# Row lengths summed on chip, key rows cleared by ScalarE and VectorE, layer weights gathered

## The diff under test

The lengths now arrive by one broadcast load. Four products with an accumulated sum pick each partition's own numbers out of it on VectorE. ScalarE clears key tiles 0 and 1 in 16 pieces each, with `keep` as the scale, and VectorE clears tile 2; Pool clears none. The layer's weights are no longer loaded whole and selected by eight products and seven sums on Pool: eight indirect gathers fetch each partition's row from DRAM.

```diff
+        "batch": np.stack([p // BACK, HALF + p // BACK, p // NWR, b], 1),
+        "row8": (NSUB * t)[:, None],
...
-                sp.dma_start(l1w[rows, :, :], l1_wT).then_inc(got_l1, 16)
...
-            def clear_written(dst, tile, got):
...
-                g.tensor_tensor(rows, rows, keep[0:n, tile, :].unsqueeze(2).broadcast_to([n, BLOCK, P]), ALU.mult).then_inc(old_ready, 1)
...
-            clear_written(kg, 2, got_kg)
-            clear_written(kg, 0, got_kg)
...
-            clear_written(kg, 1, got_kg)
-
-            pool.wait_ge(subj_ready, 1)
-            pool.wait_ge(got_l1, 16 * 2 * BT)
-            for n in range(NSUB):
-                hot = subj[:, :, n:n + 1].broadcast_to([P, NTILE, T])
-                w = l1w[:, n, :].unsqueeze(1).broadcast_to([P, NTILE, T])
-                link(g.tensor_tensor(wsel[:, :, :] if n == 0 else wtmp[:, :, :], hot, w, ALU.mult))
-                if n:
-                    link(g.tensor_tensor(wsel[:, :, :], wsel[:, :, :], wtmp[:, :, :], ALU.add))
+
+            pool.wait_ge(which_ready, 1)
+            for n in range(NTILE):
+                g.indirect_dma_start(out=wsel[:, n, :], out_offset=None, in_=l1_wT.rearrange("t s d -> (t s) d"),
+                                     in_offset=bass.IndirectOffsetOnAxis(ap=which[:, n:n + 1], axis=0)).then_inc(got_weights, 16)
...
                 if n == 0:
+                    pool.wait_ge(got_weights, 16 * NTILE)
...
-            dve.wait_ge(got_lens, 80)
+            dve.wait_ge(got_lens, 16)
+            dve.wait_ge(iota_ready, 1)
...
-            v.tensor_scalar(c_i[:, :], lens_i[:, 2:4], BLOCK - 1, None, ALU.bitwise_and)
-            v.tensor_scalar(first_i[:, :], lns("entry"), 4, None, ALU.arith_shift_right)
             link(pick_tile(lns("all"), 0))
             link(v.tensor_scalar(ui[:, :], ktile[:, 0:NTILE], cst("t16"), None, ALU.add))
-            v.tensor_copy(c_p[:, :], c_i[:, :]).then_inc(c_ready, 1)
-            v.tensor_tensor(slot[:, :], cst("slot"), first_i[:, :], ALU.add)
-            v.tensor_copy(kv_t[:, :], lns("token"))
+            for k in range(4):
+                v.scalar_tensor_tensor(hit[:, B * k:B * k + B], iota[:, 0:B], C[:, COLS["batch"][0] + k:COLS["batch"][0] + k + 1], lns("all"),
+                                       ALU.is_equal, ALU.mult, accum_out=kv_p[:, k:k + 1])
             link(v.tensor_scalar(ua[:, :], ui[:, :], BLOCK - 1, None, ALU.bitwise_and))
+            link(v.tensor_copy(kv_pi[:, :], kv_p[:, :]))
...
+            v.tensor_scalar(c_i[:, :], kv_pi[:, 2:4], BLOCK - 1, None, ALU.bitwise_and)
+            link(v.tensor_scalar(first_i[:, :], kv_pi[:, 0:NROW], 4, None, ALU.arith_shift_right))
+            link(v.tensor_tensor(slot[:, :], cst("slot"), first_i[:, :], ALU.add))
+            v.tensor_copy(c_p[:, :], c_i[:, :]).then_inc(c_ready, 1)
             permutation(0)
...
+            v.tensor_scalar(which[:, :], ktile[:, NTILE:], cst("row8"), None, ALU.add).then_inc(which_ready, 1)
...
                 if h == 0:
                     choose(range(4, NTILE))
+                else:
+                    dve.wait_ge(got_kg[2], 16)
+                    dve.wait_ge(keep_ready, 2)
+                    rows = kg[0:NENT, 2, :].rearrange("p (o d) -> p o d", o=BLOCK)
+                    v.tensor_tensor(rows, rows, keep[0:NENT, 2, :].unsqueeze(2).broadcast_to([NENT, BLOCK, P]), ALU.mult).then_inc(old_ready, 1)
...
-            act.dma_start(lens_i[0:NENT, 2:3], kv_lens.unsqueeze(1).broadcast_to([B, NWR]).unsqueeze(2)).then_inc(got_lens, 16)
-            for tile in range(2):
-                act.dma_start(lens_i[:, tile:tile + 1], kv_lens[HALF * tile:HALF * tile + HALF].unsqueeze(1).broadcast_to([HALF, BACK]).unsqueeze(2)).then_inc(got_lens, 16)
-            act.dma_start(lns("token"), kv_lens.unsqueeze(0).broadcast_to([BT, B]).unsqueeze(2)).then_inc(got_lens, 16)
...
+            def clear_written(tile, os):
+
+                for o in os:
+                    rows = kg[:, tile, P * o:P * o + P]
+                    a.activation(rows, rows, ACT.Copy, scale=keep[:, tile, o:o + 1]).then_inc(cleared, 1)
+
+            act.wait_ge(keep_ready, 2)
+            act.wait_ge(got_kg[0], 16)
+            clear_written(0, range(0, 5))
             copy_q(0)
+            root_k(1)
+            clear_written(0, range(5, 10))
             copy_q(1)
-            root_k(1)
+            clear_written(0, range(10, BLOCK))
             square_q(0)
-            take_turned(range(0, turns.index(("product", 0, 3)) + 1))
-            act.wait_ge(*took(turns.index(("product", 0, 3))))
+            k1, last_product = turns.index(("k", 1, 0)), turns.index(("product", 0, 3))
+            take_turned(range(0, turns.index(("k", 0, 0))))
+            act.wait_ge(got_kg[1], 16)
+            clear_written(1, range(0, 8))
+            take_turned(range(turns.index(("k", 0, 0)), turns.index(("rows", 1, 0))))
+            clear_written(1, range(8, BLOCK))
+            take_turned(range(turns.index(("rows", 1, 0)), k1))
+            act.wait_ge(*took(last_product))
             square_q(1)
...
-                    pe.wait_ge(old_ready, {2: 1, 0: 2, 1: 3}[tile])
+                    if tile == 2:
+                        pe.wait_ge(old_ready, 1)
+                    else:
+                        pe.wait_ge(cleared, BLOCK * (tile + 1))
```

More of the change, by code:

```diff
@@ L96 @@
 CONST, COLS = shape_constants()
-LENS = {"entry": (0, NROW), "token": (NROW, NROW + 1), "all": (NROW + 1, NROW + 1 + B), "subject": (NROW + 1 + B, NROW + 1 + 2 * B)}
+LENS = {"all": (0, B), "subject": (B, 2 * B)}
 def build(nc, x, table, kv_lens, subjects, biasT, w_qkvT, w_oT, q_gain, k_gain, k_blocks, v_blocks, l1_wT, const,
@@ L154, in build @@
         mtmp = kT[:, :, :].rearrange("p b n -> p (b n)")
-        l1w = sb("l1w", [P, NSUB, T])
         l1b = sb("l1b", [P, NSUB])
@@ L158, in build @@
         wsel = sb("wsel", [P, NTILE, T])
-        wtmp = sb("wtmp", [P, NTILE, T])
         wbd = sb("wbd", [P, NTILE, P])
@@ L173, in build @@
         first_i = sb("first_i", [P, NROW], I32)
+        kv_p = sb("kv_p", [P, 4]); kv_pi = sb("kv_pi", [P, 4], I32)
         c_i = sb("c_i", [P, 2], I32); c_p = sb("c_p", [P, 2])
         slot = sb("slot", [P, NROW])
-        kv_t = sb("kv_t", [P, 1])
+        kv_t = kv_p[:, 3:4]
+        which = sb("which", [P, NTILE], I32)
         pick = sb("pick", [P, 2 * NTILE, BT])
@@ L224, in build @@
         tok_counts_done, old_same_ready, seq_ready = sem("tok_counts_done"), sem("old_same_ready"), sem("seq_ready")
-        coddv_ready = sem("coddv_ready")
+        coddv_ready, cleared, which_ready, got_weights = sem("coddv_ready"), sem("cleared"), sem("which_ready"), sem("got_weights")
         old_ready, fresh_ready, tail_mask_ready = sem("old_ready"), sem("fresh_ready"), sem("tail_mask_ready")
@@ L411, in _ @@
             gather(kg, kc, 1, got_kg)
-            def clear_written(dst, tile, got):
-                n = rows_of[tile]
-                pool.wait_ge(got[tile], 16)
-                rows = dst[0:n, tile, :].rearrange("p (o d) -> p o d", o=BLOCK)
-                g.tensor_tensor(rows, rows, keep[0:n, tile, :].unsqueeze(2).broadcast_to([n, BLOCK, P]), ALU.mult).then_inc(old_ready, 1)
             pool.wait_ge(keep_ready, 2)
@@ L500, in _ @@
             v.memset(heat[:, :], 0.0).then_inc(heat_ready, 1)
-            link(v.memset(lens_i[NENT:P, 2:3], 0))
             dve.wait_ge(got_early, 16)
-            dve.wait_ge(got_lens, 80)
+            dve.wait_ge(got_lens, 16)
+            dve.wait_ge(iota_ready, 1)
             def pick_tile(numbers, at):
@@ L532, in block_ids @@
                                               accum_out=ids[0:n, tile:tile + 1])
-            dve.wait_ge(iota_ready, 1)
+            v.tensor_scalar(c_i[:, :], kv_pi[:, 2:4], BLOCK - 1, None, ALU.bitwise_and)
+            link(v.tensor_scalar(first_i[:, :], kv_pi[:, 0:NROW], 4, None, ALU.arith_shift_right))
+            link(v.tensor_tensor(slot[:, :], cst("slot"), first_i[:, :], ALU.add))
+            v.tensor_copy(c_p[:, :], c_i[:, :]).then_inc(c_ready, 1)
             permutation(0)
@@ L686, in pick_biases @@
                 dve.wait_ge(subj_ready, 1)
-                dve.wait_ge(got_l1, 16 * 2 * BT)
+                dve.wait_ge(got_l1, 16 * BT)
                 bt = hit[:, P:P + NTILE * NSUB].rearrange("p (n s) -> p n s", n=NTILE)
@@ L837, in _ @@
             main_mask(1)
-            take_turned(range(turns.index(("product", 0, 3)) + 1, early - 2))
+            take_turned(range(k1, early - 2))
             act.wait_ge(qss_ready, 2)
```

## The computation

```python
B, T, D = 32, 32, 256; H, G, HD = 8, 4, 32; BLOCK, WINDOW, NBLK = 16, 128, 257
q, k, v = x @ Wq.T, x @ Wk.T, x @ Wv.T              # split into heads
q, k = rope(rms(q, q_norm_scale), pos), rope(rms(k, k_norm_scale), pos)
pos = kv_lens[:, None] + arange(T)
blk = take_along_axis(block_tables, pos // BLOCK)   # tables may name one block twice
k_blocks = k_blocks.at[blk, :, pos % BLOCK, :].set(k)
v_blocks = v_blocks.at[blk, :, pos % BLOCK, :].set(v)
k_all, v_all = k_blocks[block_tables], v_blocks[block_tables]
allowed = (kpos <= pos) & (kpos > pos - WINDOW)
x = x + softmax(where(allowed, q @ k_all.T * SCALE, -inf)) @ v_all @ Wo.T
w, b = weights[subjects], bias[subjects]            # 8 sets of 32x32 and of 32
x = x + einsum('bct,bcd->bdt', x, w) + b[:, :, None]
```

## Where the time went without the edit

| what | value |
|---|---|
| time, median of 3 | 139.02 us (138.16 to 139.04) |
| profiled execution: time, span | 139.33 us, 137.5 us |
| mean granted TensorE clock | 0.863 |
| busy: TensorE, VectorE, ScalarE, Pool | 109.3, 89.2, 68.5, 75.7 us |
| chain that ended last: TensorE, issue, VectorE, ScalarE, Pool | 48, 18, 17, 11, 4% |
| busy from 31 to 52 us (21 us): TensorE, VectorE, ScalarE, Pool | 11.91, 20.76, 7.60, 20.04 us |
| granted clock from 31 to 52 us | 0.63 |
| busy from 76 to 137.5 us (the loop), TensorE | 53.98 us |
| first weights (`wT`) issued by SyncE | 3.58 us |
| ScalarE's exponentials in the loop, 128x176 | 430 ns each |

### Its profile

The page is one execution under the profiler, slowest core; times in us unless marked ns, Lnnn a source line. Parts: engine busy times, 40 slices in busy tenths (PEclk is TensorE's granted clock), DMA queues, the critical chain, the costliest instruction groups (busy, mean ns, idle before and its releaser), DMA issues.

```text
span 137.5 us, 3835 instructions
## 1 busy us (share of the span) xinstructions
PE 109.3 (80%) x1484; PEld 86.5 (63%) x1484; DVE 89.2 (65%) x272; ACT 68.5 (50%) x225; POOL 75.7 (55%) x113
## 2 busy tenths in 40 slices
PE   6930399998029929999993769999999999999962
PEld 6920399886029819998891637776656665666630
DVE  0000928959999997798094566658787878787331
ACT  0400065169042052042649797767877879687310
POOL 4500684769989999810006086775555656564400
PEclk9998579999755555799999975579999999999999
DMA  2763029999910003699999970000011002000211
GB/s 38 255 179 114 6 41 274 260 397 392 380 57 2 0 0 111 212 291 228 308 224 217 204 125 3 5 0 7 0 56 30 0 7 76 5 2 5 76 43 38
DMA packets 13590, 16.05 MB, mean 117 GB/s; under 512 B 2084, under 2 KB 11780, under 8 KB 12868
## 3 DMA queue, kind: packets, MB, share of 16 engines
q1 hardware_dynamic: 11984, 9.92, 28.3%
q0 software_dynamic: 800, 5.77, 12.7%
q10 hardware_dynamic: 788, 0.12, 0.5%
HBM read 11.87 MB, written 3.93 MB: 115 GB/s over the span
## 4 chain that ended last, share of the span: by engine, by line
PE 48%; issue 18%; DVE 17%; ACT 11%; POOL 4%; DVEq 0%; ACTq 0%; POOLq 0%
PE PB L1092 7%; ACT xboth L853 6%; PE PB L888 5%; DVE qsw L606 5%; PE PB L1058 4%; PE PB L922 4%; PE PB L972 4%; PE PB L1054 3%; PE PB L1076 3%; PE PB L1003 3%; PE PB L1082 3%; PE PB L977 3%; PE PB L1044 2%; POOL xboth L479 2%; PE PB L901 2%
## 5 line engine op out<-in xcount | busy, mean ns | idle before, releaser
L479 POOL TENSOR_TENSOR xboth<-xboth,rden 128x352 f32<-128x352 f32 x32 | 24.1, 772 | 23.1 <-DVE rden L706 23.1
L853 ACT ACTIVATE xboth<-kg,low 128x176 f32<-128x176 f32 x64 | 27.5, 430 | 11.1 <-DVE low L700 11.1
L700 DVE CUSTOM_DVE_ANT_0 kg<-PB,mask,rqS 128x176 f32<-128x176 f32 x64 | 21.5, 391 | 0.5 <-PE PB L1044 0.4
L713 DVE COPY xboth<-PB 128x512 f32<-128x512 f32 x16 | 11.1, 691 | 14.0 <-PE PB L1058 14.0
L972 PE MATMUL PB<-kv,mask 64*128 64x128 f32 (+1 forms) x96 | 9.2, 369 | 6.4 <-ACT kv L789 6.4
L1058 PE MATMUL PB<-ident,xboth 128*128 128x128 f32 x64 | 13.0, 295 | 0.0
L972 PEld LDWEIGHTS PB<-kv,mask 64*128 64x128 f32 (+1 forms) x96 | 8.7, 264 | 6.8 <-ACT kv L789 6.8
L1044 PE MATMUL PB<-kT,qT 32*64 32x176 f32 (+2 forms) x384 | 10.7, 308 | 2.4 <-ACT qT L292 2.4
L1054 PE MATMUL PB<-ident,xboth 128*128 128x128 f32 x32 | 10.6, 330 | 2.1 <-POOL xboth L479 1.4
L853 ACT ACTIVATION_READ_ACCUMULATOR xboth<-kg,low 128x1 f32 x64 | 11.9, 186 | 0.0
L418 POOL TENSOR_TENSOR kg<-kg,keep 128x2048 f32<-128x2048 f32 (+1 forms) x3 | 11.0, 3664 | 0.0
(11 more groups left out here) (179 smaller groups left out, 254.7 us busy)
## 6 DMA issues: line engine op xcount, KB each, us to landing
window_v<-vg SPq DMA_DIRECT2D x4, 512.0 KB, 4.0
vg<-window_v SPq DMA_DIRECT2D x4, 512.0 KB, 7.6
v2t<-scratch_v SPq DMA_DIRECT2D x8, 192.0 KB, 7.2
xn<-in_x SPq DMA_DIRECT2D x2, 512.0 KB, 5.6
scratch_v<-vg SPq DMA_DIRECT2D x2, 384.0 KB, 3.2
out<-xn SPq DMA_DIRECT2D x3, 256.0 KB, 2.1
wT<-in_w_qkvT SPq DMA_DIRECT2D x1, 512.0 KB, 10.7
tab<-in_table SPq DMA_DIRECT2D x2, 128.5 KB, 7.6
```

The lines of the kernel that those rows point to most:

```text
L479: nc.gpsimd.tensor_tensor(pr, pr, rden[:, n, 2 * j:2 * j + 2].unsqueeze(2).broadcast_to([P, 2, NPOS]), ALU.mult).then_inc(normed, 1)
L700: v.tensor_tensor_reduce(masked[:, n % 3, g, :], PB[:, g, 0:NPOS], mask[:, n, P * (g % 2):P * (g % 2) + NPOS], rqS[:, n, g:g + 1], 3e38, A ...
L713: v.tensor_copy(pT[:, n % 2, 0:512], PB[:, 4, :]).then_inc(p_main_ready, 1)
L853: a.activation(prob[:, n % 3, g // 2, SECOND * (g % 2):SECOND * (g % 2) + NPOS], masked[:, n % 3, g, :], ACT.Exp, scale=-1.0, bias=low[:, ...
```

## Expected

It took the opening's wait for lengths, then warm-up and first weights, and Pool's hold on VectorE as bounds; 7 + 5.7 + 3.8 + 1 - 2.4 - 1.5 - 1.5 = 12, rounded to 11, gave 128 us, range 122.5 to 132.5.

## Timing with the edit

Faster: a run takes 9.0% less time than it did.

| | before | after |
|---|---|---|
| time, median of 10 | 139.03 us (137.86 to 141.19) | 126.62 us (125.06 to 127.72) |
| ratio, 95% interval | | 0.9098 [0.9044, 0.9151] |
| profiled execution: time, span | 139.33, 137.5 us | 126.73, 124.9 us |
| mean granted TensorE clock | 0.863 | 0.928 |
| busy: TensorE, VectorE, ScalarE, Pool | 109.3, 89.2, 68.5, 75.7 us | 105.2, 81.5, 77.7, 61.9 us |

The account below looks back on a forecast made before the run.

Parts of the forecast that it names:

- a sum of 12: Whole kernel: 7 + 5.7 + 3.8 + 1 - 2.4 - 1.5 - 1.5 = 12 us gained, rounded down to 11 for collisions.
- The opening: Start to first projections: lengths near 5 us for 13.72, TensorE then bound by warm-up and first weights; about 7 us gained.
- the bound named: Ahead of the first projections: the warm-up's end and the first weights, landing near 14.3 us, against projections begun at 21.87.
- Pool against VectorE: VectorE's key work: without Pool's clears 5.7 + 3.8 us come back, about 1 us more from the selection leaving Pool.
- The 1 us for the weight selection: VectorE's key work: about 1 us more comes back as the layer's weight selection leaves Pool.
- VectorE's clear: Key tile 2: VectorE takes over the 96-row clear, 2048 elements, at a cost of about 2.4 us.
- The 1.5 us charged for Pool's rotary tables: Rotary stage: Pool's tables now fall beside VectorE's and cost perhaps 1.5 us.
- TensorE's new wait: TensorE waits for VectorE's clear and for q copies behind ScalarE's root, at 1 to 2 us.
- ScalarE's clears and Pool's gathers: 32 ScalarE pieces, about 8 us, mostly fit idle time before TensorE's turns; eight gathers of about 1.3 us before 72 us.
- The loop: Attention loop: unchanged, shifting as a whole, with no gain counted.

## Afterwards

### Why the prediction was right, and where its sum was off

**What was measured.** The change took the kernel from 139.03 to 126.62 us, 12.4 us. The main cause is the opening, in which VectorE starts on the lengths 9.46 us earlier: with the lengths changed alone the kernel took 131.57 us, 7.5 less. Taking the key clears off Pool, beside whose long products VectorE's stood still, was worth 4.5 us more (127.06 with both; 4.0 by the ratios), and gathering the weights 0.4 us (126.62), or 0.5 when done alone (138.57), neither well clear of the noise. The forecast was 128 with a range of 122.5 to 132.5, from a sum of 12.

**The opening, forecast at 7 us.** The prediction had the lengths land near 5 us and TensorE bound next by its warm-up and by the first weights near 14.3. VectorE began on them at 4.26 for 13.72, and TensorE turned x at 8.18, right behind the warm-up, for 16.07. The projections began at 14.44 for 21.87, a lead of 7.43. The wait that ended last before them was another one, though: TensorE waited 1.79 us for VectorE, which had waited 2.55 us for Pool to get past two gathers. So the bound named was not the last one, and the time was nearly the same by luck; the trace of the new kernel shows no landing of the weights, so how close they were stays open. In the profiled execution 1.7 us of the lead went again by VectorE's first rotary product, most of it as the projections ran at 0.60 of the clock between 14 and 18 us; in two variants with the same opening that stretch ran at 1.00, and the product started 1.6 and 1.7 us earlier.

**Pool against VectorE, forecast at 5.7 + 3.8 + 1 us.** Right in mechanism: VectorE's products stood still while Pool multiplied key rows beside them. The product that took 6.00 us takes 0.35, the pair that took 4.59 takes 0.75. That it is Pool's activity and not a wait for its results was shown by adding to the new kernel three Pool products that nobody reads: the products were slow again, 6.10 and 4.16 us, and the time rose by 11.1 us to 137.73. That this is nearly the old time is chance, as ScalarE and VectorE still did the clears there. DMA traffic is ruled out: between 26 and 30 us the new kernel moves 415 GB/s, more than the 389 of the old one during its slow product, and VectorE's products run at their usual pace. The 1 us for the weight selection measured 0.4 to 0.5. VectorE's clear cost 2.29 us for the 2.4 forecast. The 1.5 us charged for Pool's rotary tables beside VectorE's was not needed: Pool began its tables at 27.45 us, after VectorE had done with its own, and the one VectorE product beside them took 0.82 us for 0.68.

**The step that was mis-sized: TensorE's new wait, forecast at 1 to 2 us.** VectorE's lead over the old kernel grew from 5.75 us at the first rotary product to 14.30 at the first value merge. TensorE's was only 10.15 at its next stage, so 4.15 us went where 1.5 were counted. TensorE has four groups of matmuls that turn the old keys of tile 2, the one VectorE clears, and add the new keys. Three of them used to run during VectorE's hold-up or right behind it; now all four wait for the clear, 4.98 us idle, and take 6.69 us at 0.50 of the clock. The old kernel ran them at that level too, but had only the last, 1.8 us, left behind VectorE's final product. Moving the clear and two ScalarE copies earlier cut the wait to 1.28 us (1.71 more before the last group), kept the clock at 1.00 in that stretch, and gave 121.44 us, 5.2 us below the change as made, of which up to 1.6 may be the clock of the opening. So the prediction counted the wait, but not that all four groups would stand behind it at the lower clock.

**ScalarE's clears and Pool's gathers, forecast to fit into idle time.** They did in the profiled execution. The 32 pieces took 9.9 us of ScalarE for the 8 forecast, and ScalarE still waited 8.0 us for TensorE at its copies of transposed keys. Pool's eight gathers were issued by 41 us, and Pool was next needed at 61.5.

**The loop, forecast unchanged.** It did the same work in 60.5 us (64.37 to 124.9) for 62.4, at 0.96 of the clock for 0.92. What raised the clock there is not shown.

**The sum.** It came out right through errors that cancel. In the profiled executions the opening kept 5.75 us at the rotary product for the 7 forecast, and TensorE's wait took 4.15 for 1.5. Against that, VectorE gained 8.55 us from there to its value merge for 6.6 (5.7 + 3.8 + 1 - 2.4 - 1.5), and the stretch behind TensorE's rows and the loop gave 2.45 for none. That is 12.6 us of span for 12.1, and the nearness of the two is luck.

**What stays open.** With the clears moved alone the times were 134.83 once and about 139.9 three times, so their worth without the earlier opening is not settled; in the profile of a 139.81 us execution the opening itself ran at half clock and came 2.6 us late, and TensorE waited 7.36 us for VectorE's clear. With the lengths and clears changed and the selection left on Pool, the one profile (130.52 us, 3.5 above that kernel's median) has VectorE's clear end 2.1 us later than in the new kernel, while the medians differ by 0.4; what the selection costs in a usual execution stays open. Nor is it settled what sets the lower clock in one execution and not in another with the same opening.

### What to carry to other kernels

A VectorE instruction that takes many times its usual duration while Pool runs a long product beside it points to Pool, even where no wait ties them: price the stretch without Pool's work before anything else. When such a brake is released, look at what another engine was doing during it. Work that was hidden there, here TensorE's turns and additions for one key tile, comes to stand behind the new last step. Idle time on TensorE can cost the clock of the work behind it too, as 4.98 us of it did here and 1.28 us did not. Loads of single numbers per partition in front of everything else are worth trading for one broadcast and a few sums: here VectorE's work up to the first permutation grew from 1.5 to 3.1 us (4.26 to 7.39) and began 9.5 us earlier.

### What the runs showed of the hardware beyond that

VectorE's two-input clear also held up a gather issued on Pool. In the new kernel the issue of one weight gather takes 2.02 us among others of 0.94 to 1.09, and it is the one that starts during the clear (34.12 to 36.41 us). Pool's timeline:

```profile
33.89 1.01 POOL L440 DMA_INDIRECT wsel<-in_l_wT,which  x1 [0.30 <-issue]
35.21 2.02 POOL L440 DMA_INDIRECT wsel<-in_l_wT,which  x1 [0.30 <-issue]
37.53 0.94 POOL L440 DMA_INDIRECT wsel<-in_l_wT,which  x1 [0.30 <-issue]
```

It ends 0.82 us after the clear. With the three spare Pool products a gather starts at 42.04, takes 2.90 us and ends 0.82 us after the clear beside it, which ends at 44.12, and in the kernel with the clear moved earlier one takes 2.02 us and again ends 0.82 us after it. The Trainium skill ("SBUF — State Buffer", section "Who interferes with whom") infers that a two-input VectorE product leaves alone the writing of descriptors for DMAs that Pool issues, as it takes only the read side of the port; these three traces have it otherwise for this product and these gathers, and the measurement decides.

A VectorE product can be held through two Pool products in a row: 6.00 us before, and 6.10 with the spare ones, where Pool's second began at 25.69, 2.35 us into it. With the lengths changed alone, one VectorE product of 2.58 us ended at 27.59, about half-way through Pool's two clears (23.79 to 31.06), and the next took 3.69. Pool can be the one that is held: with the lengths and clears changed and the selection left on Pool, one of its 256-element sums, started 0.53 us into VectorE's clear, took 2.66 us where its others took 0.72 to 1.05 and ended 0.59 us behind the clear; with the clears alone one took 2.65 us and ended 0.58 behind it.
